# Transposes placed one by one between the products of layers 1 and 3 of a graph-network kernel

### What does this kernel compute?

```python
aggr = jax.ops.segment_sum(edge_features, receivers_idx, num_segments=num_vertex)
collected = jnp.concatenate([vertex_features, aggr], axis=-1)
h = jax.nn.relu(collected @ W1 + b1)
h = jax.nn.relu(h @ W2 + b2)
out = _layernorm(x + (h @ W3 + b3))
```

### What was edited?

The helper that transposed a whole block of eight becomes one that issues a single transpose. The transposes of x for step s + 1 are spread over the second half (m = 1) of layer 1 of step s: after each of its 6 products (12 in the edge stage) one or two are issued, or none. The waits that stood before the block of x now stand before that half's first product. The transposes of the gathered rows are spread over the second and third quarters (j = 1 and 2) of layer 3, whose waits stand before the second quarter. The number of products and transposes is the same.

```diff
-            def transpose(step, of, done):
+            def transpose_one(step, of, t):
                 P, J = lanes(step.c), subs(step.c)
-                for k in range(KD):
-                    for j in range(J):
-                        last = nc.tensor.transpose(xT[:, k, j * P:(j + 1) * P],
-                                                   of[0:P, j, k * LANES:(k + 1) * LANES],
-                                                   identity[0:P, 0:P])
-                last.then_inc(done, 1)
+                k, j = t // J, t % J
+                return nc.tensor.transpose(xT[:, k, j * P:(j + 1) * P],
+                                           of[0:P, j, k * LANES:(k + 1) * LANES],
+                                           identity[0:P, 0:P])
 
-            def transpose_x(step):
+            def x_ready(step):
...
-                transpose(step, xin[:, step.c // 2 % 2, step.c % 2, :, :], x_transposed)
+            def transpose_x(step, first=0, end=None):
+
+                count = KD * subs(step.c)
+                for t in range(first, count if end is None else end):
+                    last = transpose_one(step, xin[:, step.c // 2 % 2, step.c % 2, :, :], t)
+                    if t == count - 1:
+                        last.then_inc(x_transposed, 1)
 
-            def layer(step, z, operands, z_used, done):
+            def layer(step, z, operands, z_used, done, x_step=None):
...
+                    if m == 1 and x_step is not None:
+                        x_ready(x_step)
                     for n, (w, v) in enumerate(passes):
...
                         last = nc.tensor.matmul(z[:, m, 0:N], w, v, start=n == 0,
                                                 stop=n == len(passes) - 1)
-                    last.then_inc(done, 1)
+                        if n == len(passes) - 1:
+                            last.then_inc(done, 1)
+                        if m == 1 and x_step is not None:
+                            T, L = KD * subs(x_step.c), len(passes)
+                            transpose_x(x_step, n * T // L, (n + 1) * T // L)
 
-            def transpose_aggr(step):
+            def aggr_ready(step):
                 f = step - FIRST_EDGE
                 reached(pe, aggr_gathered[f.slot(2)], f.turns(2, 16 * SUB, 16 * subs(step.c)))
                 reached(pe, x_split, step.count(plus=1))
-                transpose(step, aggr[:, f.slot(2), :, :], aggr_transposed)
 
+            def transpose_aggr(step, first, end):
+                f = step - FIRST_EDGE
+                for t in range(first, end):
+                    last = transpose_one(step, aggr[:, f.slot(2), :, :], t)
+                    if t == KD * subs(step.c) - 1:
+                        last.then_inc(aggr_transposed, 1)
...
-                    layer(s, z1, operands, h1_split, z1_done)
-                if exists(s + 1) and s.c > 0:
-                    transpose_x(s + 1)
+                    layer(s, z1, operands, h1_split, z1_done,
+                          s + 1 if exists(s + 1) and s.c > 0 else None)
...
+                        if j == 1 and is_edge_step(s + 1):
+                            aggr_ready(s + 1)
                         for n, (v, w) in enumerate(passes):
                             last = nc.tensor.matmul(z3[0:P, j, :], v, w, start=n == 0,
                                                     stop=n == len(passes) - 1)
-                        if j == 0 and is_edge_step(s + 1):
-                            transpose_aggr(s + 1)
-                    last.then_inc(z3_done, 1)
+                            if j == J - 1 and n == len(passes) - 1:
+                                last.then_inc(z3_done, 1)
+                            if j in (1, 2) and is_edge_step(s + 1):
+                                T, L, at = KD * subs(s.c + 1), 2 * len(passes), (
+                                    (j - 1) * len(passes) + n)
+                                transpose_aggr(s + 1, at * T // L, (at + 1) * T // L)
```

More of the change, by code:

```diff
@@ L901, in transpose_aggr @@
                 reached(pe, x_split, step.count(plus=1))
-                transpose(step, aggr[:, f.slot(2), :, :], aggr_transposed)
+            def transpose_aggr(step, first, end):
[4 more added lines that the diff above has]
+                        last.then_inc(aggr_transposed, 1)
+            x_ready(Step(0, 0))
             transpose_x(Step(0, 0))
+            x_ready(Step(0, 1))
             transpose_x(Step(0, 1))
```

### What does the profiler show before the change?

The page is one execution under the profiler, slowest core; times in us unless marked ns, Lnnn a source line. Parts: engine busy times, 40 slices in busy tenths (PEclk is TensorE's granted clock), DMA queues, the critical chain, the costliest instruction groups (busy, mean ns, idle before and its releaser), DMA issues.

```text
span 1312.6 us, 25871 instructions
## 1 busy us (share of the span) xinstructions
PE 1271.3 (97%) x7662; PEld 1120.8 (85%) x7662; DVE 1158.1 (88%) x2538; ACT 980.4 (75%) x1703; POOL 510.1 (39%) x528
## 2 busy tenths in 40 slices
PE   6999999999999999999999999999999999999991
PEld 5888888888888888888888888888998888888880
DVE  4888888888888999999999999999978888888882
ACT  5787878787878788878888888888866666656561
POOL 0000000000000555655655656556233666767654
PEclk9999999999999999999999999999999999999996
DMA  9566776677653668777687787786533444344421
GB/s 292 187 243 240 269 260 240 242 264 261 247 212 145 199 198 253 205 214 245 205 225 227 201 248 207 210 244 173 179 119 112 130 121 141 131 137 139 135 74 47
DMA packets 94277, 256.70 MB, mean 196 GB/s; under 512 B 17174, under 2 KB 31248, under 8 KB 81852
## 3 DMA queue, kind: packets, MB, share of 16 engines
q1 hardware_dynamic: 63408, 207.28, 45.2%
q0 software_dynamic: 30816, 48.78, 16.7%
HBM read 116.43 MB, written 142.03 MB: 197 GB/s over the span
## 4 chain that ended last, share of the span: by engine, by line
PE 95%; issue 1%; DMA 1%; ACT 1%; DVE 1%; POOL 1%; POOLq 0%; DVEq 0%
PE z L894 57%; PE z L935 26%; PE xT L862 10%; PE xT L949 3%; POOL out_dram L550 1%; DMA out_dram<-y,out_at 1%; DMA xin<-in_x_dram 0%; DVE h_lo L663 0%; ACT h_hi L580 0%; ACT z L582 0%; ACT x_hi L572 0%; DVE x_lo L655 0%; DVE y L829 0%; ACT y L635 0%; DVE above L702 0%
## 5 line engine op out<-in xcount | busy, mean ns | idle before, releaser
L580 ACT ACTIVATE h_hi<-z,bias 128x512 fp32r<-128x512 f32 (+1 forms) x492 | 339.7, 690 | 196.9 <-PE z L894 189.8
L582 ACT ACTIVATE z<-z,bias 128x512 f32<-128x512 f32 (+1 forms) x492 | 324.6, 660 | 0.0
L663 DVE TENSOR_TENSOR h_lo<-z,h_hi 128x1024 fp32r<-128x1024 f32 (+1 forms) x246 | 297.3, 1208 | 3.0 <-ACT z L582 2.9
L655 DVE TENSOR_TENSOR x_lo<-xT,x_hi 128x1024 fp32r<-128x1024 f32 (+1 forms) x122 | 148.4, 1217 | 74.3 <-ACT x_hi L572 72.6
L512 POOL DMA_INDIRECT aggr_table<-sums,add_at x98 | 166.4, 1698 | 110.6 <-DMA aggr_table<-sums,add_at 68.7
L935 PE MATMUL z<-hi_w,h_hi 128*128 128x256 f32 (+1 forms) x980 | 198.7, 283 | 2.1 <-DVE y L829 2.1
L935 PE MATMUL z<-hi_w,h_lo 128*128 128x256 f32 (+1 forms) x980 | 196.6, 281 | 0.0
L935 PE MATMUL z<-lo_w,h_hi 128*128 128x256 f32 (+1 forms) x980 | 196.6, 282 | 0.0
L635 ACT ACTIVATE y<-y,minus_mean,rstd 128x256 f32<-128x256 f32 (+1 forms) x344 | 183.0, 595 | 1.1 <-DVE minus_mean L778 1.1
L834 DVE BATCH_NORM_STATS2 stats<-y 128x6 f32<-128x256 f32 (+1 forms) x490 | 172.2, 414 | 6.1
L935 PEld LDWEIGHTS z<-hi_w,h_hi 128*128 128x128 f32 (+1 forms) x980 | 159.0, 189 | 12.2 <-issue 2.2
(11 more groups left out here) (82 smaller groups left out, 2046.2 us busy)
## 6 DMA issues: line engine op xcount, KB each, us to landing
aggr_table<-zeros SPq DMA_DIRECT2D x40, 1280.0 KB, 9.8
out_dram<-y SPq DMA_DIRECT2D x48, 1024.0 KB, 4.0
xin<-in_x_dram SPq DMA_DIRECT2D x47, 1024.0 KB
dst_add<-in_dst_dram SPq DMA_DIRECT2D x48, 256.0 KB, 4.2
e_in<-in_edge_attr_dram SPq DMA_DIRECT2D x24, 512.0 KB, 5.1
x_edge<-xg SPq DMA_DIRECT2D x24, 512.0 KB
xin<-x_edge SPq DMA_DIRECT2D x24, 512.0 KB, 5.0
xg<-in_x_dram,x_from POOLq DMA_INDIRECT x98
```

What stands on the lines that cost most here:

```text
L580: nc.scalar.activation(hi[:, step.slot(2), m, 0:N], z[:, m, 0:N], ACT.Relu, bias=bias[:, m:m + 1]).then_inc(high_done, 1)
L582: nc.scalar.activation(z[:, m, 0:N], z[:, m, 0:N], ACT.Relu, bias=bias[:, m:m + 1]).then_inc(relu_done, 1)
L655: nc.vector.tensor_tensor(lo[:, :, 0:N], xT[:, :, 0:N], hi[:, :, 0:N].bitcast(FP32), ALU.subtract).then_inc(x_split, 1)
L663: nc.vector.tensor_tensor(lo[:, step.slot(2), :, 0:N], kept[:, :, 0:N], hi[:, step.slot(2), :, 0:N].bitcast(FP32), ALU.subtract).then_inc( ...
```

### How long did it take before?

| what | value |
|---|---|
| time, median of 3 runs | 1314.68 us (1314.43 to 1315.13) |
| the profiled execution's own time | 1314.39 us |
| its span in the profile | 1312.6 us |
| busy: PE (matmul), PEld (weight load) | 1271.3 us (97%), 1120.8 us (85%) |
| busy: VectorE, ScalarE, GpSimd | 1158.1 us (88%), 980.4 us (75%), 510.1 us (39%) |
| mean granted TensorE clock | 0.991 |
| transposes on TensorE | 980 of x, 196 of gathered rows |

### Faster or slower?

The edit cost 2.4% of the run time.

| what | before | after |
|---|---|---|
| time, median | 1314.56 us (1314.18 to 1315.13) | 1346.95 us (1345.5 to 1348.38) |
| ratio to before, 95% interval | | 1.0237 (1.0224 to 1.0249) |
| span of the profiled execution | 1312.6 us | 1344.1 us |
| PE busy | 1271.3 us | 1294.2 us |
| mean granted TensorE clock | 0.991 | 0.991 |

A forecast was written before the change was run, and what follows sets the result against it. The prediction took TensorE, 97% busy, to bound the kernel. Plain steps add nothing; a wait of about 0.4 us over 24 full edge steps adds 10 us to 1314.56 us, giving 1324 us, range 1314 to 1332.

The forecast's parts named there:

- A transpose costs 0.109 us in either place: TensorE, block of eight against between products: each transpose was expected to take the same 0.109 us in both.
- The rival that the prediction named: Transposes between products: a long product hides a weight load, 0.05 us less each, 59 us, about 1266 us; chance 0.18 faster.
- The deadline of the gathered rows: Edge stage, layer 1: last transpose 1.43 us later, a_lo ends at 1114.91, TensorE waits 0.36 us; 10 us over 24 steps.
- The term that was too small: Edge stage, wait for a_lo: the semaphore was to bring the 0.36 us wait to about 0.4 us.
- The step that failed: Plain stage: with the same 0.109 us a transpose between products, no gain and no loss for 98 plain steps.
- The term that was only mentioned: Edge stage: the later end of layer 1, which delays x_hi, may add a little; no size given.

### Why the prediction had the direction right and the size wrong

The prediction expected 1324 us: 10 us more than before, all of them one wait in the edge steps. The kernel took 1347.0 us, 32.4 us more than before.

**The main cause.** TensorE's products and transposes take the same time in both kernels; most of the 32 us, about 26 us by slots, are three waits, because results that other engines have to work on now leave TensorE later. With x put back into a block and the gathered rows one by one, the kernel took 1330.9 us and an edge slot 13.54 us instead of 13.03: the wait for `a_lo`, 0.51 us, 12 us in all. With the gathered rows put back into a block and x one by one, it took 1332.3 us: the 49 plain slots with edge sums, in which TensorE also adds up edge rows through masks that VectorE builds, lasted 10.30 us instead of 10.07, 10 us in all, the wait for these masks; and edge slots 13.17 us, 0.14 us over before or 4 us in all, the wait for `x_lo`. Over the kernel before, which took 1314.8 us beside them, these are 16.1 us and 17.5 us, together 33.5 us, and the whole change cost 32.4 us. That these sums agree so well is partly luck: in the profiles of those two runs 2.0 us and 4.7 us came before the first counted slot, with TensorE at 0.50 of its clock for part of the time, against 0.8 us in the profile of the whole change, where the clock was at 1.00. The times by slot do not contain the start and are the firmer proof. What is left of the 31.5 us between the profiles of the whole change and of the kernel before is small: 0.02 us a slot in the plain stage, about 1 us in the edge slots and some 3 us at the start, in the last plain slots and at the end, which no run took apart.

**A transpose costs 0.109 us in either place.** This step of the prediction held. The 41 plain slots without edge sums went from 9.34 to 9.36 us with eight transposes moved in each. The rival that the prediction named, that a long product would hide a weight load in the 0.109 us and save 59 us, came to nothing. The Trainium skill says, in "TensorE: Matmul & The Clock Gate", section "Step-by-step: what each phase is for", that TensorE pulls weight loads ahead, so that the next tile's weights load while the present matmul runs. The trace agrees for the load of a transpose's operand: in the kernel before, the first such load already started at 602.00, with the product ahead of the block and 0.24 us before its transpose. In the block, where a transpose has only another transpose ahead of it, it cost the same 0.109 us as after a product. Why it is 0.109 us, when a quarter of a 512-column product's 0.235 us would be 0.059 us, no run here shows.

**The deadline of the gathered rows.** The prediction read that `a_lo` was there 1.07 us early and would come 1.43 us later, and put the wait at 0.36 us, with the semaphore 0.4 us, 10 us in all. The wait came there and measured 0.51 us a slot, 12 us. The term that was too small is the time from the end of `a_lo` to the product that waits for it: it is 0.14 us, where 0.04 us had been allowed for the semaphore. Spreading the same transposes over one quarter of layer 3, which ends them 0.71 us earlier, took 0.51 us off each edge slot (13.74 to 13.23), so lateness and not alternation was the price.

**The step that failed.** The prediction said that the 98 plain steps would neither gain nor lose, because a transpose costs the same between products. It looked at TensorE's rate and not at what the last product of layer 1 sets off. That product now stands behind six transposes and ends 0.65 us later. ScalarE takes its ReLU first and `x_hi` after it, VectorE takes `x_lo`, `h_lo` and then the masks, and TensorE needs the masks in the same slot. ScalarE had been late for that ReLU anyway and takes up a part of the 0.65 us; the masks come 0.30 us later. Before, they were complete 0.37 us ahead of use, and TensorE goes on only 0.33 us after they are complete, so nearly nothing was to spare and 49 slots came to wait about 0.24 us each, 10 us in all. Half of the rows for this were in the trace of the kernel before: the masks ended at 608.41 us and were used at 608.78 us. That 0.33 us of the 0.37 us are needed shows only in the trace of the kernel after. With the masks built ahead of `x_lo` and all else as in the change, these slots went back from 10.30 to 10.07 us and the kernel from 1347.0 to 1338.0 us.

**The term that was only mentioned.** The prediction said that the later end of layer 1 in the edge steps, which delays `x_hi`, "may add a little", and gave it no size. It did: TensorE waits for `x_lo`, 0.14 us in each edge slot with the gathered rows in a block, 4 us over the stage.

### What carries over to other kernels?

On an engine that is busy all the time, moving work without changing its amount is not neutral: list every result that the moved instructions delay, follow each through the other engines to where the busy engine needs it again, and read from the trace how early it is there today. Here three such results were complete 0.37, 0.75 and 1.07 us ahead of use (masks, `x_lo`, `a_lo`). Of that, TensorE needs 0.33 us after the masks and about 0.14 us after the other two, and delays of 0.30, 0.76 and 1.43 us used up the rest each time. The delay of a result can be smaller than that of the instruction that sets it off, when an engine on the way was late anyway: 0.65 us at layer 1's last product became 0.30 us at the masks. Transposes can be spread among products where their result, and what the products behind them feed, is early enough: the gathered rows spread over one quarter of layer 3 caused no wait for `a_lo`, and spread over two quarters they cost 0.51 us a slot.

### What was not expected of the hardware?

- A wait of some tenths of a microsecond on TensorE hardly shows as idle time. Of the 0.51 us a slot for `a_lo` the list of waits has 5.9 us in 24 slots, 0.25 us each, and the 10 us for the masks are not in PE's list at all. They appear as the distance from one start to the next, and as a longer row (0.72 instead of 0.62 us, 0.38 instead of 0.28 us).
- At the start, TensorE waits once for `h_lo`, 2.68 us in five of the six profiles and 3.01 us in the sixth. From the end of that wait on the granted clock was at 1.00, the higher of its two levels, 2.4 GHz, in the profiles of before, of the whole change and of the transposes over one quarter. In the other three it fell to 0.50, 1.2 GHz, during the wait or at its end, for some 3 us, and for almost 7 us in the one with the wait of 3.01 us, and the first counted slot came 2.0, 3.6 and 4.7 us later than before, against 0.8 and 1.3 us in the two changed kernels that kept the clock. The five equal waits of 2.68 us stand on both sides, so the length of the wait alone does not decide it; no run here shows what does.
